# A four-layer graph network: node products for eight groups at once, and two reorderings in the edge loops

## The diff under test

- The weights of the node products are laid out once at the start as diagonal blocks (four groups for 16 to 32 and for 32 to 16 channels, eight for 16 to 32 behind the norm). `W_gcn` and `W1` of the third layer are multiplied into one 16 x 32 matrix beforehand. A transpose turns eight groups at once, a product takes four or eight groups at once.
- The rectifier of the hidden rows is split between ScalarE and VectorE.
- Layer 0: `pack` copies the destination rows first, then the gathered rows; the copy of the message (`parts0`) and that of the roots, which frees the gather buffer, stand behind it. A new semaphore tells ScalarE when the packed rows were read.
- Layer 2: VectorE makes the three columns of the next chunk ahead of its second eviction; TensorE's first pick of the next chunk stands ahead of the second fold.

```diff
@@ -121,7 +121,12 @@
         b1c_0 = sb("b1c_0", [128, 1])
         w2_0 = sb("w2_0", [128, 2 * C])
         b2r_0 = sb("b2r_0", [EP, 2, C])
-        wg = sb("wg", [C, PC])
+        w12_8 = sb("w12_8", [128, 4, H2])
+        b1c_8 = sb("b1c_8", [128, 1])
+        w2_8 = sb("w2_8", [128, 4, C])
+        zr_8 = sb("zr_8", [128, 8, 2 * C])
+        mask8 = sb("mask8", [128, 8])
         w1_2 = sb("w1_2", [PC, H2])
         b1c_2 = sb("b1c_2", [H2, 1])
         w2_2 = sb("w2_2", [H2, C])
...
@@ -384,10 +392,16 @@
         p_folded = [p_e, p_xt]
         dig_f = dig_p.bitcast(F32)
-        turned = dig_f[0:C, 0:NP * G]
-        features = dig_f[0:PC, NP * G:2 * NP * G]
-        hidden = dig_g.bitcast(F32)[0:H2, 0:NP * G]
-        p_turned, p_features, p_hidden2, p_rooted = (p_xt, p_e), (p_a, p_pick), (p_b, p_d), (p_a, p_b)
+        turned = dig_f[:, 0:4 * NP]
+        hidden = dig_g.bitcast(F32)[:, 0:2 * 4 * NP].rearrange("p (h n) -> p h n", h=2)
+        repeats = prod[:, :, :, :].rearrange("p t a c -> p (t a c)")
+        wg = repeats[0:PC, 384:384 + C]
+        mask4 = repeats[:, 512:520].rearrange("p (k q) -> p k q", k=2)
+        wg_8, copies16, copies32 = repeats[0:PC, 0:128], repeats[0:C, 128:256], repeats[0:H2, 256:384]
+        p_repeated = p_xt[:, 0:H2 + 2 * C + C + 1]
+        p_hidden2, p_rooted = (p_a, p_b), (p_a, p_b)
+        half_columns = (4 * NP, 3 * NP)
         digits_s = feat[:, :].bitcast(F16)
         def unit_masked(n, u, s):
...
@@ -426,8 +440,8 @@
         def numbered(names):
             return {what: n + 1 for n, what in enumerate(names)}
-        products = [(what, q) for what in ("turned", "features", "hidden") for q in range(H)] + ["update"]
-        rooted = [("turned3", q) for q in range(H)] + [("rooted", k) for k in range(2)]
+        products = ["turned", ("hidden", 0), ("hidden", 1), "update"]
+        rooted = ["turned3"] + [("rooted", k) for k in range(2)]
         node_step = numbered(["counted", "degrees", "unsorted", "within"])
         any_step = numbered([*node_step, "sums0", "sums1", "sums2", *products, *rooted, "sums3"])
         sorted_step = numbered([*node_step, "carry0", "sums0", "sums1", "carry2", *products, *rooted, "carry3"])
...
@@ -460,7 +474,8 @@
                 sp.dma_start(b1c_0[d * H0:(d + 1) * H0, :], b1_0.rearrange("(k a) -> k a", a=1)).then_inc(s_w, 16)
                 sp.dma_start(w2_0[d * H0:(d + 1) * H0, d * C:(d + 1) * C], w2_0t).then_inc(s_w, 16)
                 sp.dma_start(b2r_0[:, d, :], b2_0.rearrange("(a c) -> a c", a=1).to_broadcast((EP, C))).then_inc(s_w, 16)
-            sp.dma_start(wg[:, :], wg_t).then_inc(s_w, 16)
+            with nc.allow_non_contiguous_dma(reason="a small weight, turned"):
+                sp.dma_start(wg[:, :], wg_t.rearrange("c f -> f c")).then_inc(s_w, 16)
             sp.dma_start(w1_2[:, :], w1_2t).then_inc(s_w, 16)
             sp.dma_start(b1c_2[:, :], b1_2.rearrange("(k a) -> k a", a=1)).then_inc(s_w, 16)
             sp.dma_start(w2_2[:, :], w2_2t).then_inc(s_w, 16)
...
@@ -843,10 +864,9 @@
             def hidden2(step):
-                for q in range(H):
-                    act.wait_ge(s_node, step[("hidden", q)])
-                    nc.scalar.activation(hidden[:, q * LO:(q + 1) * LO], p_hidden2[q % 2][0:H2, 0:LO], ACT.Relu,
-                                         bias=b1c_2[:, 0:1]).then_inc(s_relu, 1)
+                act.wait_ge(s_node, step[("hidden", 0)])
+                nc.scalar.activation(hidden[:, 0, :], p_hidden2[0][:, 0:4 * NP], ACT.Relu,
+                                     bias=b1c_8[:, 0:1]).then_inc(s_relu, 1)
             def layer3(put_in=lambda s, chunk: None):
...
@@ -887,10 +907,14 @@
                 def pack(i, s):
                     act.wait_ge(s_gat[0][s], (i + 1) * ((CT - PT[0]) * 16))
                     act.wait_ge(s_put_in[0], 2 * i + s + 2)
-                    nc.scalar.activation(packed[:, s, :, 0, :], gat[:, s, :, 0:C], ACT.Copy)
+                    act.wait_ge(s_xfree, 2 * i + s + 1)
+                    nc.scalar.activation(packed[:, s, :, 1, :], wide[:, bass.ds(i * (2 * CT) + s * CT, CT), :], ACT.Copy)
+                    nc.scalar.activation(packed[:, s, :, 0, :], gat[:, s, :, 0:C], ACT.Copy).then_inc(s_packed, 1)
+                def roots(s):
                     nc.scalar.activation(rs[:, s, :], gat[:, s, :, C], ACT.Copy).then_inc(s_gfree[0], 1)
-                    nc.scalar.activation(packed[:, s, :, 1, :], wide[:, bass.ds(i * (2 * CT) + s * CT, CT), :],
-                                         ACT.Copy).then_inc(s_packed, 1)
                 def squares_late(s, chunk):
...
@@ -902,6 +926,9 @@
                     pack(i, s)
+                    if behind:
+                        parts0(chunk - 2, (0,))
+                    roots(s)
                     hidden0(s, chunk)
                     if behind:
                         onehots_s0(s, chunk - 2)
...
@@ -918,19 +945,17 @@
                 act.wait_ge(s_xd, 1)
                 put_in0(0, 0)
                 put_in0(1, 1)
+                act.sem_inc(s_xfree, 2)
                 pack(0, 0)
+                roots(0)
                 hidden0(0, 0)
                 squares_late(0, 0)
                 act.wait_ge(s_xd, BLOCKS)
                 ahead0(0, 1, 1, behind=False)
-                parts0(0, (0,))
                 ahead0(1, 0, 2)
                 with act.Fori(0, PAIRS - 2) as j:
-                    parts0(2 * j + 1, (0,))
                     ahead0(j + 1, 1, 2 * j + 3)
-                    parts0(2 * j + 2, (0,))
                     ahead0(j + 2, 0, 2 * j + 4)
-                parts0(CHUNKS - 3, (0,))
                 ahead0(PAIRS - 1, 1, CHUNKS - 1, more=False)
                 parts0(CHUNKS - 2, (0,))
                 onehots_s0(0, CHUNKS - 2)
...
@@ -1211,16 +1236,40 @@
                 c.link(v.scalar_tensor_tensor(na[:, :, :], nh[:, :, :], -1.0, ncc[:, :, :], ALU.add, ALU.mult))
                 c.link(v.scalar_tensor_tensor(nx[:, :, :], na[:, :, :], 0.1, nb[:, :, :], ALU.add, ALU.add))
+            def weights_on_diagonal():
+                dve.wait_ge(s_w, 16 * W_LOADS)
+                v.tensor_copy(wg_8.rearrange("f (g c) -> f g c", g=8), wg[:, :].unsqueeze(1).to_broadcast((PC, 8, C)))
+                v.tensor_copy(copies16.rearrange("i (g c) -> i g c", g=8),
+                              identity[0:C, 0:C].unsqueeze(1).to_broadcast((C, 8, C)))
+                v.tensor_copy(copies32.rearrange("k (g j) -> k g j", g=4),
+                              identity[0:H2, 0:H2].unsqueeze(1).to_broadcast((H2, 4, H2))).then_inc(s_spread, 1)
+                pairs = mask8[:, :].rearrange("p (q r) -> p q r", r=2)
+                v.tensor_tensor(mask4[:, 0, :], mask8[:, 0:4], mask8[:, 4:8], ALU.add)
+                c.link(v.tensor_tensor(mask4[:, 1, :], pairs[:, :, 0], pairs[:, :, 1], ALU.add))
+                dve.wait_ge(s_repeated, 1)
+                for out, at, width, mask, groups in ((w12_8, 0, H2, mask4[:, 0, :], 4), (zr_8, H2, 2 * C, mask8[:, :], 8),
+                                                     (w2_8, H2 + 2 * C, C, mask4[:, 1, :], 4)):
+                    v.tensor_tensor(out[:, :, :], p_repeated[:, at:at + width].unsqueeze(1)
+                                    .to_broadcast((128, groups, width)),
+                                    mask.unsqueeze(2).to_broadcast((128, groups, width)), ALU.mult)
+                c.link(v.tensor_copy(b1c_8[:, :], p_repeated[:, H2 + 3 * C:H2 + 3 * C + 1]))
+                dve.sem_inc(s_spread, 1)
+            def keep_turned():
+                v.tensor_copy(turned[:, 0:3 * NP], p_xt[:, 0:3 * NP])
+                v.tensor_copy(turned[0:64, 3 * NP:4 * NP], p_xt[0:64, 3 * NP:4 * NP]).then_inc(s_feat, 1)
             def nodes2(scale):
                 c.link(v.scalar_tensor_tensor(nb[:, :, :], na[:, :, :], scale, ncc[:, :, :], ALU.mult, ALU.add))
                 c.link(v.tensor_tensor(na[:, :, :], nb[:, :, :], over_channels(dis[:, :]), ALU.mult))
                 dve.sem_inc(s_feat, 1)
-                for q in range(H):
-                    dve.wait_ge(s_node, step[("turned", q)])
-                    v.tensor_copy(turned[:, q * LO:(q + 1) * LO], p_turned[q % 2][0:C, 0:LO]).then_inc(s_feat, 1)
-                for q in range(H):
-                    dve.wait_ge(s_node, step[("features", q)])
-                    v.tensor_copy(features[:, q * LO:(q + 1) * LO], p_features[q % 2][0:PC, 0:LO]).then_inc(s_feat, 1)
+                dve.wait_ge(s_node, step["turned"])
+                keep_turned()
+                dve.wait_ge(s_node, step[("hidden", 1)])
+                v.tensor_scalar(hidden[:, 1, 0:half_columns[1]], p_hidden2[1][:, 0:half_columns[1]], b1c_8[:, 0:1], 0.0,
+                                ALU.add, ALU.max).then_inc(s_relu, 1)
                 dve.wait_ge(s_node, step["update"])
                 c.link(v.tensor_tensor(nb[:, :, :], p_c[0:NP, 0:G * C].rearrange("p (g c) -> p g c", g=G),
```

(105 more changed lines are left out.)

## The program it belongs to

```python
def gcn(x, edge_index):                       # third layer
    h = x @ W_gcn.T                           # 16 -> 48
    deg = segment_sum(ones, dst) + 1
    dis = rsqrt(deg)
    agg = segment_sum(h[src] * (dis[src] * dis[dst])[:, None], dst) + h * (dis * dis)[:, None]
    return x + relu(agg @ W1.T + b1) @ W2.T + b2        # 48 -> 32 -> 16

h = relu(layernorm(x)); x = x + sheaf(h, src, dst)      # first: edge MLP 32 -> 64 -> 16, both ways, two reflections,
                                                        # messages added to both ends, scaled by degrees
h = relu(layernorm(x)); x = x + species(h, src, dst, w) # second: w*xi*xj / (5 + 0.9*xi + 0.1*xj), added at src
h = relu(layernorm(x)); x = x + gcn(h, edge_index)
h = relu(layernorm(x))                                  # fourth: edge MLP 16 -> 128 -> 256, a 16x16 matrix per edge
weights = (relu(edge_attr @ W1 + b1) @ W2 + b2).reshape(-1, 16, 16)
x = x + segment_sum(einsum('ei,eio->eo', h[src], weights), dst) + h @ root
```

## Baseline

| | |
|---|---|
| median of 3 runs | 3335.1 us (3333.64 to 3335.51) |
| profiled execution: its time, its span | 3336.81 us, 3334.8 us |
| granted TensorE clock, mean of the span | 0.886 |
| busy: TensorE, VectorE, ScalarE, GpSimd | 2691.4, 2674.5, 1336.6, 2236.7 us |
| window 260 to 1100 us (layer 0): busy TensorE, VectorE, ScalarE; granted clock | 791.09, 743.78, 484.57 us; 0.95 |
| window 2022 to 2396 us (layer 2): busy TensorE, VectorE, ScalarE, GpSimd; granted clock | 314.47, 303.42, 179.17, 212.36 us; 0.93 |
| window 2396 to 2510 us (nodes behind layer 2): busy TensorE, VectorE; granted clock | 54.45, 27.39 us; 0.51 |
| chain in that window: first transpose of `na`; update added; first transpose of `nh`; last copy of rows | 2440.07; 2475.65; 2486.45; 2501.92 us |
| VectorE's idle time ahead of 195.90 us, ended by the DMA `stat_m<-starts` | 36.98 us |

### Its profile

The page is one execution under the profiler, slowest core; times in us unless marked ns, Lnnn a source line. Parts: engine busy times, 40 slices in busy tenths (PEclk is TensorE's granted clock), DMA queues, the critical chain, the costliest instruction groups (busy, mean ns, idle before and its releaser), DMA issues.

```text
span 3334.8 us, 55379 instructions
## 1 busy us (share of the span) xinstructions
PE 2691.4 (81%) x16042; PEld 2151.5 (65%) x16042; DVE 2674.5 (80%) x5692; ACT 1336.6 (40%) x2368; POOL 2236.7 (67%) x2308
## 2 busy tenths in 40 slices
PE   5608999999999606999999997888568888989882
PEld 5606887787877505989898884555335665666661
DVE  8856999798999739999999986888636888888883
ACT  0004665565665304666666663545202221212120
POOL 0167777777777367887777764556416777777774
PEclk8556999899999857999999998999758999989896
DMA  3031111111111122211111113434202121211111
GB/s 119 9 111 19 19 19 19 32 19 33 19 34 17 35 75 63 28 30 30 29 27 31 31 17 85 120 111 119 81 2 47 34 56 44 45 50 39 50 33 25
DMA packets 152637, 150.39 MB, mean 45 GB/s; under 512 B 61663, under 2 KB 134597, under 8 KB 149372
## 3 DMA queue, kind: packets, MB, share of 16 engines
q1 hardware_dynamic: 85628, 126.25, 12.7%
q0 software_dynamic: 66944, 23.48, 6.9%
HBM read 119.56 MB, written 30.02 MB: 45 GB/s over the span
## 4 chain that ended last, share of the span: by engine, by line
PE 24%; DVE 23%; POOL 23%; issue 19%; DMA 7%; ACT 3%; DVEq 1%; POOLq 0%; ACTq 0%; SPq 0%
POOL gat L665 18%; PE p_ends L1976 7%; DMA gat<-table,istage 5%; DVE prod L1519 3%; PE p_pair L2056 3%; PE p_pair L2178 3%; DVE stat_m L1169 2%; POOL last_rows L724 2%; DVE wide L1578 2%; DVE wide L1589 2%; DVE stat_m L1505 2%; POOL starts L714 2%; PE p_ends L2069 1%; DVE onehot L1078 1%; DVE onehot L1151 1%
## 5 line engine op out<-in xcount | busy, mean ns | idle before, releaser
L665 POOL DMA_INDIRECT gat<-table,istage x1750 | 1838.0, 1050 | 551.5 <-issue 459.1
L1976 PE MATMUL p_ends<-onehot,stat_m 128*112 128x448 bf16 x4000 | 944.6, 389 | 21.6 <-DVE onehot L1151 10.2
L1976 PEld LDWEIGHTS p_ends<-onehot,stat_m 128*112 128x112 bf16 (+1 forms) x4000 | 872.2, 305 | 74.5 <-issue 54.2
L1151 DVE TENSOR_SCALAR onehot<-iota_lo,lstage 128x448 bf16<-128x448 f16 x1000 | 333.9, 347 | 66.5 <-PE p_ends L1976 66.2
L860 ACT ACTIVATE hid<-p_pair,b1c 128x512 f32<-128x512 f32 x200 | 126.7, 684 | 496.1 <-PE p_pair L2316 496.1
L665 POOL DMA_INDIRECT gat<-table2f,istage x200 | 199.9, 999 | 150.8 <-ACT wide L983 97.9
L795 ACT ACTIVATE ea<-iota_lo,lstage 128x448 f16<-128x448 f16 x200 | 122.1, 658 | 294.2 <-PE p_ends L1976 229.3
L2056 PEld LDWEIGHTS p_pair<-w,hid 128*128 128x128 f32 x1600 | 204.1, 200 | 41.1 <-issue 40.2
L2178 PE MATMUL p_pair<-stat_m,tabs 112*112 112x512 f16 x800 | 195.1, 388 | 36.3 <-ACT stat_m L977 21.6
L2338 PE MATMUL p_pair<-w2t,hid 128*128 128x256 f32 x800 | 211.2, 410 | 9.7 <-DVEq L1873 9.5
L2056 PE MATMUL p_pair<-w,hid 128*128 128x32 f32 x1600 | 210.6, 282 | 0.0
(11 more groups left out here) (338 smaller groups left out, 5386.8 us busy)
## 6 DMA issues: line engine op xcount, KB each, us to landing
onehot<-digits_t SPq DMA_DIRECT2D x100, 336.0 KB, 3.8
gat<-table,istage POOLq DMA_INDIRECT x1750, 2.4
running<-wide SPq DMA_DIRECT2D x15, 1280.0 KB, 4.7
stat_m<-starts SPq DMA_DIRECT2D x10, 1600.0 KB, 6.4
onehot<-digits_t SPq DMA_DIRECT2D x50, 224.0 KB
stat_m<-digits_t SPq DMA_DIRECT2D x50, 178.5 KB
packed<-digits_t SPq DMA_DIRECT2D x25, 336.0 KB, 4.4
stat_m<-digits_t SPq DMA_DIRECT2D x25, 336.0 KB
```

The lines of the kernel that those rows point to most:

```text
L665: pool.indirect_dma_start(row(s, t, d), None, table, bass.IndirectOffsetOnAxis(istage[:, s, d, t:t + 1], 0)).then_inc(landed[s], 16)
L1151: row = v.tensor_scalar(onehot_row(4, g, 0, k), iota_lo[0:EP, :], lstage[:, s, 0, t:t + 1], None, ALU.is_equal)
L1976: last = te.matmul(acc, masks[:, s, q, :, g * og + k], onehot_row(ring, g, d, k), start=False, stop=False, skip_group_check=True)
```

## Expected

The prediction took the node stages as one chain without overlap and GpSimd as layer 0's bound. From 3335 us it took 36.5 (node stages), 12 (layer 2) and 2 (layer 0): about 3285 us, between 3270 and 3302.

## Measured

The kernel now needs 1.6% less time.

The changed kernel takes 3283.4 us (median of 4 runs, 3276.85 to 3289.09), against 3335.3 us for the kernel before. The ratio is 0.9843 with a 95% interval of 0.9825 to 0.9860: about 52 us, or 1.6%, faster. The profiled execution took 3279.69 us at a granted TensorE clock of 0.888 (0.886 before).

A forecast was written before the change was run, and what follows sets the result against it.

The forecast's parts named there:

- the node stages: Node products between the second and third message layers, alone on the chain: about 36.5 us saved, from 27 and 9.5.
- layer 2: Loop over picked tiles: columns ahead of the second eviction end TensorE's wait, 0.3 us in 50 chunks, counted as 12 us.
- layer 0: Earlier packing shortens TensorE's 44.3 us wait for packed rows, but GpSimd is the bound; counted as 2 us.
- that part: Rooted products behind the normalization: 14.7 us from their first transpose at 2486.45 become about 5.2, saving 9.5 us.
- The part ahead of the norm: Node products from 2440.07 to 2475.62: 35.6 us become about 8.5, saving 27 us.
- The two wide hidden products: In the node products ahead of the normalization: two hidden products, about 2.7 us for 784 columns.
- the update products: In the node products ahead of the normalization: seven products at some 0.45 us each, 3.1 us.
- the forecast's way to a slower kernel: Roots copy behind a 0.67 us copy: GpSimd waits 45 us more, layer 2 gains nothing, near 3344 us; slower: chance 0.01.
- The diagonal weights: Built while VectorE waits 37 us for row starts, so they cost nothing.

## Looking back

### Why the prediction was right, and where its terms were off

The forecast was 3285 us, between 3270 and 3302, in three terms: 36.5 us from the node stages, 12 from layer 2, 2 from layer 0. Measured is 3283.4 us; the traces give 39.5, 11.3 and 5.3 us. That the total agrees to 2 us is partly luck: the terms add up to 50.5 us and the medians lie 51.9 apart, but the two traces, of one execution each, lie 57.1 apart.

**Main cause: the node stage, 39.5 of 52 us.** That TensorE's small products stood alone on the chain, so that what they lose comes off the end, was right. The kernel before with the new node products alone took 3296.8 us, 39.5 us less than before (26 to 45 by the interval of the ratio), and layer 3 behind it stayed as long (782.9 us before, 781.1 in that run). The products behind the graph sums shrank from 36.3 to 8.0 us, those for the last layer's table from 18.7 to 7.6.

Four things make up the 28.3 us of the first of these. Multiplying two weights beforehand took away seven wide products, 9.1 us (from 2445.36 to 2454.47 in the old chain). The hidden products, seven of 448 columns, became two, one of 448 and one of 336: 10.6 to 1.9 us. The update products fell from 28 to 7, 10.6 to 2.9 us. Turning the rows, with its copies, fell from 5.3 to 1.8 us; against that stands 0.7 us of a rectifier that TensorE now waits for. For the table 28 products became four, 10.6 to 3.6 us, and 4.2 us of turning the normalized rows ahead of them went (from 2486.45 to 2490.60 in the old chain).

For the update it is shown that the number of products is what counts: with the 7 cut into 28 again, all else as changed, they took 10.65 us. For the other terms this rests on the traces before and after.

**The term was too small by 3 us, more than half of it because of a start that was read too late.** The forecast took 2486.45 as the first transpose of the normalized rows, and so 14.7 us for that part. The old timeline shows an earlier start:

```profile
2484.04 0.91 PE L2262 MATMUL p_xt<-identity,nh 112*16 112x112 f32 x4 [8.43 <-DVEq L1233]
...
2485.78 0.61 DVE L1237 COPY stat_m<-p_xt 16x448 f32<-16x448 f32 x1
...
2486.45 0.92 PE L2262 MATMUL p_xt<-identity,nh 112*16 112x112 f32 x4 [0.75 <-DVE stat_m L1237]
```

2486.45 is the third batch of transposes, held up by a copy that VectorE made only after splitting the table. The chain shows only what came last, and in that stretch it ran through VectorE. From the last step of the norm (2483.53) to 2486.45 it was 2.9 us before, and to the first product for the table it is 3.0 us after (2438.79 to 2441.77). So the new transposes and copies, which the forecast counted at 1.8 us behind 2486.45, fall in time that the old kernel spent too, and the part gave 11.2 us and not 9.5. The part ahead of the norm gave 28.3 us and not 27. The two wide hidden products were forecast at 2.7 us one behind the other and took 1.91 us; the update products were forecast at 3.1 us and took 2.89; and the forecast's own terms add up to 8.2 us, where it went on with 8.5.

**Layer 2 was right: 12 forecast, 11.3 measured.** The three column copies ahead of the second eviction, with the next chunk's first pick ahead of the second fold, cut TensorE's wait ahead of that pick from 14.8 us in 45 chunks to 4.1 us in 18; between the scans a chunk fell from 6.44 to 6.15 us in the mean of two. The forecast's 6.53 us was the longer of two distances that alternate; the other is 6.34. With the early columns and the pick left behind the fold, the kernel took 3305.0 us and layer 2 was 16.7 us longer than with both: the fold then waits 0.45 us for the later eviction.

**Layer 0: right in mechanism, the size 2 against 5.3 us in the trace.** GpSimd's 13 gathers a chunk bound much of it, so ScalarE's earlier packing could give little, though TensorE had stood 44.3 us waiting for packed rows; 35.0 us of that wait are still there. With the packing put back alone the kernel took 3287.9 us against 3283.4, 4.5 us, less than the spread of either. With one gather of 13 left out, the kernel took 3265.8 us with the old packing, 22.1 less, and 3233.7 with the new: the same move is then worth 32.1 us. What the forecast left out is that GpSimd did not bind in every chunk: from 694.89 to 733 us the old chain runs through TensorE and ScalarE's packing, and only the new one through GpSimd. Where GpSimd had run ahead, the half microsecond that TensorE waited in a chunk could come through until GpSimd bound again; that this makes up the 5.3 us is read from the two chains and not shown by a run of its own. The roots copy behind a longer one, which frees the gather buffer later and was the forecast's way to a slower kernel, cost nothing: GpSimd waited 4.2 us for it, 4.9 before.

**The diagonal weights were free, as forecast.** VectorE builds them from 158.66 to 162.19 us, and then stands idle for the row starts until 195.78; the first edge-MLP product begins 0.2 us later than before.

What remains open is the exact worth of layer 0's packing. The runs of the kernels with and without it overlap. Their traces do not: layer 0 takes 880.8, 882.4 and 882.9 us in the three traces with the old packing and 13 gathers, and 875.6, 875.8 and 877.9 us in the three with the new one.

### What to carry to other kernels

Where TensorE works alone on a chain at a low clock with many products of 16 to 64 columns, count the products and not their columns: a block-diagonal weight multiplies mostly zeros and still took 2.9 us in place of 10.6. Wide products are another matter: one of 448 columns took 1.51 us here. Before counting an engine's wait as a gain, ask whether another engine issues without a pause in the same window: here TensorE's 44.3 us of waiting were worth about 5 us, because GpSimd had only 0.3 us of issue between gathers. When a producer's work is moved ahead, look at what it delays and whether the consumer's order waits for that: one of two matching moves alone made layer 2 5.4 us longer than before. And the chain gives the last release, not the first start; for the length of a part read the timeline as well.

### What the runs showed of the hardware

At a granted clock of 0.50 to 0.51 (the 1.2 GHz level) a float32 product with 112 stationary columns took 0.38 us, in two records of 0.19 us, whether it had 16 or 32 moving columns and whether 16, 32 or 128 rows (10.60 us for 28 with 16 rows and 32 columns, 10.57 and 10.65 us with 32 and 128 rows and 16 columns); with 64 columns it was 0.41 us (2.89 for 7). The groups name the load of the stationary side as the companion: 10.5 us busy in each. The Trainium skill, "TensorE: Matmul & The Clock Gate", section "LDWEIGHTS (loading the stationary operand)", says that a load's time goes by its columns and not by its rows. The traces agree: a record of a load of 112 columns has 301 ns with 16 rows, 301 with 32 and 306 with 128, one of 32 or 48 columns 144 to 153 ns. The page's figure, columns divided by 1.2, would give an estimate of 93 ns for 112 columns; the records have 301 to 306 ns and follow each other at 189 ns, one load and one product each time, and the measurement decides.

Two products with 64 rows each, one on the upper and one on the lower half of TensorE's rows, with 448 and 336 columns, took 1.86 us together. One after the other they would be 2.6 us by the 1.51 us that a product of 448 columns took before (10.59 us for seven). The Trainium skill, same page, "Part 3: Packing small matmuls — row/col tiling", says that products at different row positions run at the same time, which would explain that. No run here puts both on the same rows, so the cause of the overlap is not shown. The group of the kernel after:

```profile
L2333 PE MATMUL p_pair<-stat_m,w x4: 764/938/1111, 2425.4 to 2426.3; 64*128 64x448 f32 x2, 64*128 64x336 f32 x2
```

The four records start within 0.9 us (2425.4 to 2426.3), though their own times are 0.76 to 1.11 us each, 3.75 us in sum.
